# Three of sixteen states a tile turned by TensorE and multiplied with C by ScalarE

**Trace summary.** One profiled execution on the slowest core, in us unless ns is written; L12 is line 12 of the kernel. 1 busy time (PEld: TensorE's weight loads), 2 busy tenths in 40 slices (PEclk: granted clock), 3 DMA queues, 4 the chain that ended last, 5 costly groups with the idle time before them and its releaser, 6 DMA issues. The chain is left out here.

```text
span 6705.0 us, 97790 instructions
## 1 busy us (share of the span) xinstructions
PE 5904.4 (88%) x32252; PEld 3656.6 (55%) x32252; DVE 6135.1 (92%) x7735; ACT 4675.2 (70%) x8698; POOL 5335.4 (80%) x4329
## 2 busy tenths in 40 slices
PE   6888888888888888888888888888888869999999
PEld 3555555555555555555555555555555547777776
DVE  6999999999999999999999999999999986666666
ACT  3777777777777777777777777777777753433433
POOL 2999999999999999999999999999999970111100
PEclk8999999999999999999999999999999979999999
DMA  6222222222222222222222222222222212222222
GB/s 263 103 103 103 103 103 103 103 103 103 103 103 103 103 103 103 103 103 103 103 103 103 103 103 103 103 103 103 103 103 103 100 63 69 89 74 88 79 83 71
DMA packets 175200, 681.46 MB, mean 102 GB/s; under 512 B 28044, under 2 KB 28268, under 8 KB 141668
## 3 DMA queue, kind: packets, MB, share of 16 engines
q1 hardware_dynamic: 174692, 675.21, 27.1%
HBM read 502.35 MB, written 153.88 MB: 98 GB/s over the span
## 5 line engine op out<-in xcount | busy, mean ns | idle before, releaser
L938 POOL TENSOR_TENSOR dbx<-u,bb 128x512 f32<-128x512 f32 x3072 | 3819.7, 1274 | 37.7 <-DVE p_da L774 18.6
L774 DVE TENSOR_TENSOR_SCAN p_da<-p_da,state_v,dbx 128x512 f32<-128x512 f32 x2112 | 2621.4, 1274 | 53.0 <-ACT p_da L621 52.9
L621 ACT ACTIVATE p_da<-dt,neg_a 128x512 f32<-128x512 f32 x3072 | 2073.6, 687 | 84.8 <-DVE h L781 9.2
L1072 PEld LDWEIGHTS p_yt<-ident,hc_v 128*128 128x128 f32 x8448 | 1115.4, 152 | 1157.1 <-issue 828.5
L1072 PE MATMUL p_yt<-ident,hc_v 128*128 128x128 f32 x8448 | 1391.9, 295 | 190.3 <-DVE hc_v L790 189.9
L790 DVE TENSOR_TENSOR hc_v<-cc,p_da 128x512 f32<-128x512 f32 x2112 | 1392.0, 666 | 0.0
L947 POOL TENSOR_TENSOR hc_g<-h,cc 128x512 f32<-128x512 f32 x960 | 1221.4, 1272 | 119.8 <-DVE h L781 119.7
L781 DVE TENSOR_TENSOR_SCAN h<-p_da,state_g,dbx 128x512 f32<-128x512 f32 x960 | 1218.4, 1269 | 59.1 <-issue 30.6
L1003 PE MATMUL p_g<-xs,win 128*128 128x512 f32 x2304 | 1171.9, 603 | 73.5 <-ACT zt L573 36.7
L638 ACT ACTIVATE state_v<-p_da 128x1 f32<-128x1 f32 x2112 | 350.9, 166 | 957.2 <-DVE hc_v L790 945.0
L999 PE MATMUL p_g<-xb,cdiag 128*128 128x512 f32 x1536 | 792.6, 624 | 130.6 <-ACT halo L561 130.5
(11 more groups left out here) (155 smaller groups left out, 7288.2 us busy)
## 6 DMA issues: line engine op xcount, KB each, us to landing
bb<-bc_spill SPq DMA_DIRECT2D x128, 1024.0 KB, 10.1
cc<-bc_spill SPq DMA_DIRECT2D x128, 1024.0 KB, 9.9
xc_spill<-xc SPq DMA_DIRECT2D x96, 512.0 KB, 2.6
z_spill<-zt SPq DMA_DIRECT2D x96, 512.0 KB, 3.9
xj<-xc_spill SPq DMA_DIRECT2D x192, 256.0 KB, 4.1
zj<-z_spill SPq DMA_DIRECT2D x192, 256.0 KB, 2.7
cc<-x SPq DMA_DIRECT2D x48, 768.0 KB, 6.0
xc<-in_x SPq DMA_DIRECT2D x33, 768.0 KB, 11.5
```

Source lines behind the costliest of these rows:

```text
L621: nc.scalar.activation(p_da[n % RD][:], dt[:, d % 2, :], ACT.Exp, scale=neg_a[:, d, n:n + 1])\
L774: nc.vector.tensor_tensor_scan(psum, psum, dbx[:, n % RB, :], state_v[:, d, k:k + 1], ALU.mult, ALU.add).then_inc(s_scan, 1)
L938: nc.gpsimd.tensor_tensor(dbx[:, n % RB, :], u[:, d % 2, :], bb[:, n, :], ALU.mult)\
L1072: last = nc.tensor.matmul(p_yt[d % 2][:, b * P:(b + 1) * P], product[:, b * P:(b + 1) * P], ident[:], start=False, stop=n == NS - 1, is_tr ...
```

**Old kernel.**

| | before |
|---|---|
| median of three runs | 6706.06 us (6704.48 to 6706.81) |
| the profiled execution, its own time | 6707.13 us |
| span of its profile | 6705.0 us |
| TensorE matmul (PE) busy | 5904.4 us, 88% |
| TensorE weight load (PEld) busy | 3656.6 us, 55% |
| DVE busy | 6135.1 us, 92% |
| ScalarE (ACT) busy | 4675.2 us, 70% |
| GpSimd (POOL) busy | 5335.4 us, 80% |
| DMA moved | 681.46 MB |

**Computes.**

```python
xb, z = split(norm(x) @ in_proj)            # 384 -> 2 x 768 channels
xc = silu(causal_conv4(xb))
dt, B, C = split(xc @ x_proj)               # 24, 16 and 16 values a token
dt = softplus(dt @ dt_w + dt_b)             # 768 channels
for t in tokens:                            # 16 states n for each channel d
    h[d, n] = exp(dt[d] * A[d, n]) * h[d, n] + dt[d] * xc[d] * B[n]
    y[d] = sum_n h[d, n] * C[n]
y = (y + xc * D) * silu(z)
x1 = x + y @ out_proj
out = x1 + window_attention(norm(x1))
```

**Change tried.** States 4, 7 and 11 of each tile get no product from DVE or GpSimd. Their scans write to `h`, which has seven places in place of five; `turn_state` transposes h with four matmuls into the `p_yt` bank that the tile does not sum in, and ScalarE's `times_ct` multiplies each 128-token block by a column of C (`ct`, C transposed, made once a chunk by `turn_c` and `copy_ct`) while it copies the block to SBUF (`hct`). `turn_back` of the next tile then adds the three products, transposed back, to the turned sum. GpSimd multiplies states 0, 5, 6 and 12, DVE the nine others. DVE's ring `hc_v` has four places (five before), the lags behind the scan are new, the places of the projections, of the normalisation and of the copies in the 96 slots are new, and three of C's sixteen rows are no longer broadcast to all partitions. The waits of `out_step` and of the last output steps follow.

```diff
-BY_POOL = (0, 3, 6, 9, 12)
-BY_DVE = tuple(n for n in range(NS) if n not in BY_POOL)
-NDV, NPL = len(BY_DVE), len(BY_POOL)
-
-RB, RH, RD = 4, 5, 4
-RV, RG = 5, 3
-LAG, LAG_V, LAG_G = 3, 2, 3
+BY_POOL = (0, 5, 6, 12)
+BY_TURN = (4, 7, 11)
+BY_DVE = tuple(n for n in range(NS) if n not in BY_POOL + BY_TURN)
+BY_H = tuple(sorted(BY_POOL + BY_TURN))
+BY_C = tuple(n for n in range(NS) if n not in BY_TURN)
+NDV, NPL, NTN, NHS = len(BY_DVE), len(BY_POOL), len(BY_TURN), len(BY_H)
+LAST_ADDED = max(BY_DVE + BY_POOL)
+
+RB, RH, RD = 4, NHS, 4
+RV, RG = 4, 3
+TURN_STATE_AT, TIMES_CT_AT, KEEP_AT = (8, 9, 13), (8, 12, 14), 13
+LAG, LAG_V, LAG_G = 4, 2, 6
 OUT_BANK = (1, 1, 0)
 
-MEAN_AT, CENTRE_AT, SQUARE_AT = 2, (3, 7, 9), (7, 8, 9)
-VAR_AT, RSTD_AT, NORM_AT = 12, 11, (15, 16, 17)
-OUT_AT, OUT_SLOTS, RESIDUAL_AT = (9, 15, 19), (3, 1, 1), (14, 20, 23)
-IN_AT, IN_SLOTS = (20, 39, 57), (18, 18, 19)
-COPY_LATER, SILU_LATER = 2, (4, 2, 3)
-X_AT, COPY_X_AT, SCALE_AT = (80, 82, 83), 83, (87, 90, 92)
-
-COPY_Y_AT, TURN_AT, GATE_AT = 3, 4, 6
-DT_AT, SOFTPLUS_AT, SKIP_AT, DT_X_AT = 6, 6, 8, 15
+MEAN_AT, CENTRE_AT, SQUARE_AT = 4, (4, 7, 10), (3, 7, 9)
+VAR_AT, RSTD_AT, NORM_AT = 11, 10, (14, 15, 17)
+OUT_AT, OUT_SLOTS, RESIDUAL_AT = (7, 12, 18), (4, 4, 3), (11, 17, 24)
+IN_AT, IN_SLOTS = (22, 41, 59), (18, 18, 19)
+COPY_LATER, SILU_LATER = 0, (9, 6, 3)
+X_AT, COPY_X_AT, TURN_C_AT, COPY_CT_AT, SCALE_AT = (78, 80, 81), 82, 85, 86, (88, 89, 93)
+
+COPY_Y_AT, TURN_AT, GATE_AT = 1, 5, 6
+DT_AT, SOFTPLUS_AT, SKIP_AT, DT_X_AT = 6, 6, 12, 12
 
 
...
+CC_ROWS = len(BY_C)
...
-        state_g = sb("state_g", [P, ND, NPL])
+        state_h = sb("state_h", [P, ND, NHS])
+        ct = sb("ct", [P, 2, NT, NS])
+        hct = sb("hct", [P, NTN, NT, P])
...
             def load_c(q, k):
-                src = bc_d[q, NS + 4 * k:NS + 4 * k + 4, :].rearrange("(o n) t -> o n t", o=1).to_broadcast([P, 4, CH])
-                sp.dma_start(cc[:, 4 * k:4 * k + 4, :], src).then_inc(s_cl[k], 16)
+                these = [n for n in BY_C if n // 4 == k]
+                at, count = BY_C.index(these[0]), len(these)
+                src = bc_d[q, NS + these[0]:NS + these[0] + count, :].rearrange("(o n) t -> o n t", o=1)
...
                 act.wait_ge(s_hcv, m * NDV + k + 1 + C_HCV)
                 nc.scalar.activation(state_v[:, d, k:k + 1], p_da[n % RD][:, CH - 1:CH], ACT.Copy).then_inc(s_stv, 1)
 
+            def copy_ct(q):
+                act.wait_ge(s_ctm, q + 1)
+                if q > 1:
+                    act.wait_ge(s_ht, (q - 1) * (ND * NTN) + NTN)
+                turned = p_g[1][:, 0:NT * 64].rearrange("p (b c) -> p b c", c=64)
+                nc.scalar.activation(ct[:, q % 2], turned[:, :, 32 + NS:64], ACT.Copy).then_inc(s_ct, 1)
+
+            def times_ct(i, d, n):
+                m, k = i * ND + d, BY_TURN.index(n)
+                act.wait_ge(s_tm, m * NTN + k + 1)
+                if k == 0:
+                    act.wait_ge(s_yb, m + 1 + C_ONE)
+                if d == 0 and k == 0:
+                    act.wait_ge(s_ct, i + 1)
+                for b in range(NT):
+                    last = nc.scalar.activation(hct[:, k, b, :], p_yt[(d + 1) % 2][:, b * P:(b + 1) * P], ACT.Copy,
+                                                scale=ct[:, i % 2, b, n:n + 1])
+                last.then_inc(s_ht, 1)
...
+            copy_ct(0)
...
+                        if n in TIMES_CT_AT:
+                            times_ct(i, d, BY_TURN[TIMES_CT_AT.index(n)])
                         if n < NS - RD:
                             decay(i, d, n + RD)
...
+                    if n in BY_POOL:
+                        dve.wait_ge(s_hcg, m * NPL + BY_POOL.index(n) + 1)
+                    elif m:
+                        dve.wait_ge(s_tm, (m - 1) * NTN + BY_TURN.index(n) + 1)
+                    dve.wait_ge(s_stg, m + C_ONE)
+                    nc.vector.tensor_tensor_scan(h[:, k, :], psum, dbx[:, n % RB, :], state_h[:, d, k:k + 1],
                                                  ALU.mult, ALU.add).then_inc(s_scan, 1)
 
             def times_c(i, d, n):
@@ -787,15 +828,13 @@
                 dve.wait_ge(s_hvf, m * NDV + k + 1)
                 if d == 0 and n == min(k for k in BY_DVE if k // 4 == n // 4):
                     dve.wait_ge(s_cl[n // 4], i * 16 + 16)
-                nc.vector.tensor_tensor(hc_v[:, (m * NDV + k) % RV, :], cc[:, n, :], p_da[n % RD][:], ALU.mult)\
+                nc.vector.tensor_tensor(hc_v[:, (m * NDV + k) % RV, :], cc[:, BY_C.index(n), :], p_da[n % RD][:], ALU.mult)\
                     .then_inc(s_hcv, 1)
 
-            def keep_state(i, d, k):
-
-                n = BY_POOL[k * RH + RH - 1]
-                dve.wait_ge(s_scan, (i * ND + d) * NS + n + 1 + C_SCAN)
-                nc.vector.tensor_reduce(state_g[:, d, k * RH:(k + 1) * RH], h[:, :, CH - 1:CH], AX.X, ALU.max)\
-                    .then_inc(s_stg, 1)
+            def keep_states(i, d):
+
+                dve.wait_ge(s_scan, (i * ND + d) * NS + BY_H[-1] + 1 + C_SCAN)
+                nc.vector.tensor_reduce(state_h[:, d, :], h[:, :, CH - 1:CH], AX.X, ALU.max).then_inc(s_stg, 1)
 
...
-                        if n in BY_POOL and BY_POOL.index(n) % RH == RH - 1:
-                            keep_state(i, d, BY_POOL.index(n) // RH)
+                        if n == KEEP_AT:
+                            keep_states(i, d)
                         if i == 0 and d * NS + n == AFFINE_AT[0]:
...
+            pool.sem_inc(s_hcg, NPL)
 
             def dt_x(i, d):
                 m, r = i * ND + d, d % 2
@@ -944,7 +983,7 @@
                 pool.wait_ge(s_hgf, m * NPL + k + 1)
                 if d == 0 and n == min(k for k in BY_POOL if k // 4 == n // 4):
                     pool.wait_ge(s_cl[n // 4], i * 16 + 16)
-                nc.gpsimd.tensor_tensor(hc_g[:, (m * NPL + k) % RG, :], h[:, k % RH, :], cc[:, n, :], ALU.mult)\
+                nc.gpsimd.tensor_tensor(hc_g[:, (m * NPL + k) % RG, :], h[:, BY_H.index(n), :], cc[:, BY_C.index(n), :], ALU.mult)\
                     .then_inc(s_hcg, 1)
 
             pool.wait_ge(s_w, 16 * N_LOADS)
@@ -959,10 +998,15 @@
 
                         if n >= LAG and n - LAG in BY_POOL:
                             times_c(i, d, n - LAG)
+                        if n < LAG and i + d > 0 and n - LAG + NS in BY_POOL:
+                            times_c(*((i, d - 1) if d > 0 else (i - 1, ND - 1)), n - LAG + NS)
                         if n == DT_X_AT and (d < ND - 1 or i + 1 < NCH):
                             dt_x(*((i, d + 1) if d < ND - 1 else (i + 1, 0)))
 
             chunks(pool, body)
+            for n in range(NS - LAG, NS):
+                if n in BY_POOL:
+                    times_c(NCH - 1, ND - 1, n)
...
-                    pe.wait_ge(s_xd, i + 1)
+                    pe.wait_ge(s_ct, i + 1)
...
+                pe.wait_ge(s_ht, m * NTN + NTN)
...
                     product, used = hc_v[:, (m * NDV + k) % RV, :], s_hvf
                 else:
                     k = BY_POOL.index(n)
-                    pe.wait_ge(s_hcg, m * NPL + k + 1 + RH)
+                    pe.wait_ge(s_hcg, m * NPL + k + 1 + NPL)
                     product, used = hc_g[:, (m * NPL + k) % RG, :], s_hgf
                 for b in range(NT):
                     last = nc.tensor.matmul(p_yt[d % 2][:, b * P:(b + 1) * P], product[:, b * P:(b + 1) * P],
-                                            ident[:], start=False, stop=n == NS - 1,
+                                            ident[:], start=False, stop=n == LAST_ADDED,
                                             is_transpose=True, skip_group_check=True)
                 last.then_inc(used, 1)
 
...
+                                            ident[:], start=b == 0, stop=m == 0, is_transpose=True,
+                                            skip_group_check=True)
+                for k in range(NTN if m else 0):
+                    pe.wait_ge(s_ht, (m - 1) * NTN + k + 1 + NTN)
+                    for b in range(NT):
+                        last = nc.tensor.matmul(p_yt[(d + 1) % 2][:, b * P:(b + 1) * P], hct[:, k, b, :],
+                                                ident[:], start=False, stop=k == NTN - 1, is_transpose=True,
+                                                skip_group_check=True)
+                last.then_inc(s_yb, 1)
+
+            def turn_c(q):
+
+                pe.wait_ge(s_xd, q + 1)
+                for b in range(NT):
+                    last = nc.tensor.matmul(p_g[1][:, b * 64:(b + 1) * 64], xd[:, b * P:(b + 1) * P],
+                                            ident[0:64, 0:64], start=True, stop=True, is_transpose=True)
+                last.then_inc(s_ctm, 1)
+
+            def turn_state(i, d, n):
+
+                m, k = i * ND + d, BY_TURN.index(n)
+                pe.wait_ge(s_scan, m * NS + n + 1 + C_SCAN)
+                if m + 1 < NCH * ND:
+                    pe.wait_ge(s_dt, m + 2)
+                else:
```

(38 more changed lines are left out.)

**Predicted.** DVE and GpSimd were taken to bound the scan tile together. With no engine above 26.3 us, a tile of 27.0 us was taken, 0.85 us less in about 190 tiles, 160 us: 6545 us, range 6450 to 6690.

**After the run.** Change in run time: -1.6%.

The changed kernel takes 6597.35 us (6597.32 to 6599.81, 4 runs) beside 6705.8 us for the kernel before on the same chip: the ratio is 0.9839, with a 95% interval of 0.9822 to 0.9856, so 108.5 us less. It lies inside the forecast range; the forecast itself, 6545 us, had half as much again (160 us). DVE's last scan starts at 5479.8 us before and at 5372.3 us after, so the scan layer ends near 5500 us and not near 5700, and nearly the whole gain lies in it. The last 1095 us of both spans hold the same work: DVE is busy for 731 and 732 us of them, TensorE for 1078 and 1077.

What follows compares the result with a forecast made beforehand.

Steps and rivals of the forecast that it cites:

- That both bounds had to fall: Scan tile: DVE (27.3 us busy of 27.85) and GpSimd (27.1) bound it together; both falling by nearly the same lets it shrink.
- DVE's and GpSimd's terms: Per scan tile: DVE loses two products, about 1.2 us, to 26.1; GpSimd loses one 1.23 us instruction, to 25.9.
- The idle time: Scan tile taken as 27.0 us, not 26.6, as all four engines are close to the limit and DVE's idle time should grow.
- TensorE's term: Per scan tile: 12 more 128x128 transposes at 0.16 us each, 2.0 us, so busy time goes from 24.3 to 26.3 us.
- ScalarE's term: Per scan tile: 12 products of 128 columns at 0.27 us, 3.2 us, less two state copies: 21.8 becomes 24.7 us.
- DVE's idle time for decays: DVE's idle time for ScalarE's decays in the scan layer, 13.6 us in 50 tiles on one row, should grow.
- TensorE's waits at the shared bank: Three waits a tile for ScalarE make DVE's idle time grow by over 1.6 us, about 6780 us; slower 0.15.

**Why the prediction was right, and where it missed.**

**Main cause of the outcome.** DVE and GpSimd bounded the scan tile together, 27.34 and 27.09 us busy of 27.85, and the change took 1.1 to 1.2 us from both. That relief alone, made in the kernel before by cutting two of DVE's products and one of GpSimd's to one column, is worth 128 us. With the relief in the changed kernel's places, lags, rings and choice of states, and without the turned path (transpose, ScalarE's product, transpose back), the kernel took 6486.4 us, 219 us under before; which of these four brings the other 90 us is not shown. The turned path takes 111 us of the 219 back, which leaves the measured 108.5 but for a microsecond. Most of what it takes back is ScalarE's: with one 512-column product in place of four of 128 columns for each turned state (three of the four blocks then get the wrong column of C) the changed kernel took 6510.3 us instead of 6597.4, and DVE's wait for decays fell from 131.6 to 61.7 us.

**That both bounds had to fall** was right. With only DVE's two products cut to one column, the kernel before gained 21.6 us: GpSimd stayed at 27.09 us busy a tile, and 71 of the 150 us in which DVE's scans stood (1000 to 5000 us) lay in waits that ended just after one of GpSimd's factors was done. With one product of GpSimd cut too it gained 128 us. GpSimd's product cut alone was not run; DVE's 27.34 us of work leave it at most 0.51 us of the tile.

**DVE's and GpSimd's terms** held: DVE forecast at 26.1 us a tile and measured at 26.22, GpSimd at 25.9 and 25.88.

**The idle time** is the term that was mis-sized, and it is most of the 52 us that were missed (0.2 us in 190 tiles, 40 us). The forecast let DVE's idle time grow by 0.4 us a tile to 0.9 and took a tile of 27.0 us; it grew by 0.60 to 1.11, and the tile took 27.33. Three waits make it up in the trace: 54 us more for ScalarE's decays, 41 more for TensorE's mean and 19 for the output projection.

**TensorE's term** was too large: 2.0 us a tile more was forecast for twelve more transposes (24 for the turned path, less twelve of the three products that DVE and GpSimd no longer make), and busy time rose by 0.78 (24.29 to 25.07). The forecast's price of 0.16 us each was the busy time of scattered groups of four with their tails. The twelve that turn the products back run in one row and took 0.123 us each (215.1 us for 1752), so that all transposes together rose by 1.08 us a tile (843.5 us in 71.8 tiles, 939.1 in 73.2). The matmuls of dt_w became shorter by their records, 802 to 640 ns, and gave 0.32 of it back.

**ScalarE's term** was near for the new products, 0.27 us each against 0.284, and too large in the sum (24.7 against 24.16). The forecast said that DVE's idle time for decays would grow, and it did. What it did not see is that this load would count for more than TensorE's. It named TensorE's waits at the shared bank as the way to a slower kernel. Those waits came, over 100 us of TensorE behind ScalarE's products in 300 to 5500 us, but they are not what DVE waited for: with the wide product on ScalarE they grew (103 to 126 us before the transposes of h) while the kernel gained 87 us. And with three quarters of the new transposes left out the kernel gained just 34 us, and DVE's wait for decays went only from 131.6 to 123.7.

The fixed part of each ScalarE instruction is why cutting one product into four matters. One product of 128 columns lasts 373 ns and one of 512 lasts 683 ns, four times the columns for 1.8 times the time; four of 128 one after the other take 1.14 us (654.1 us for 2304 of them). The Trainium skill, ScalarE: Activation LUTs, under "What ACT_TABLE_LOAD costs", gives 186 ns plus 0.833 ns a column, 93 ns more for a column operand, and an overlap of 93 ns back to back. By these figures one product would be an estimated 386 and 706 ns, and the trace agrees within 4%. Four one after the other would be an estimated 1.27 us; the trace has 1.14, so that two neighbours overlap by 119 ns here.

**The new places as such.** The forecast's sum gave them no term, nor the new lags and rings, and no reason for that; so that 0.85 us a tile came near is in part luck, as relief alone in the old arrangement brought 128 us and not some 220. The places bring no gain by themselves: the kernel before with its old split and only the new places took 6818.7 us, 114 us more. The same places with the lighter split and no turned path gave 6486.4 us, while the lighter load in the old places, lags, rings and states gave 6576.1. So the arrangement and the split belong together; which part of it is worth what stays open. DVE's wait for the mean, which TensorE now makes in the very slot in which DVE wants it, is the same with and without the turned path (41.7 and 42.6 us), so it comes with the places.

**What to carry to other kernels.**

Where two engines are both within 3% of the length of a tile, relief of one alone is worth little (22 us here, 128 with both), so look at the second before moving work. When work goes to an engine that feeds the bound one, look at its longest uninterrupted block and not only at its sum: ScalarE was busy for 24.2 us of 27.3, and still all of DVE's waits for decays in 1000 to 5000 us lay around the 4.6 us of two silus with their table loads. A product cut into four pays the fixed part of the instruction four times; 1.36 us of ScalarE a tile were worth 87 us here.

**What the runs showed of the hardware.**

TensorE's granted clock differed between the kernels, and more work on TensorE did not lower it. The mean in 3000 to 5000 us, of the two levels 1.2 and 2.4 GHz as a share of the upper:

| kernel | transposes a tile | TensorE busy, us of 2000 | granted clock |
|---|---|---|---|
| changed, no turned path | 60 | 1732.55 | 0.91 |
| changed, a quarter of the new transposes | 66 | 1714.34 | 0.95 |
| before | 72 | 1744.36 | 0.93 |
| changed | 84 | 1834.73 | 0.96 |
| changed, wide product on ScalarE | 84 | 1839.49 | 0.97 |

The kernels with 84 transposes have the highest clock, but the one with 66 lies above the one with 72, and it has the least busy time of all. So neither the number of transposes nor the busy time orders them, and what does stays open. The time of a 512-column matmul with the input weights, 2000 to 3400 us, without the turned path and with it:

```profile
L1041 PE MATMUL p_g<-xs,win 128*128 128x512 f32 x608 | 315.7, 638 | 0.0
```

```profile
L1047 PE MATMUL p_g<-xs,win 128*128 128x512 f32 x635 | 319.1, 597 | 0.0
```

The kernel before, at 0.93, took 603 ns in the same stretch. The Trainium skill, TensorE: Matmul & The Clock Gate, in "Part 4: PE-mode transpose", says that transposes don't count as work for the clock in the way that matmuls do. These runs neither bear that out nor refute it: twelve or 24 more transposes a tile went with a higher clock in some pairs and not in others, and where they stand among the matmuls changed with their number.

The two table loads around the silus take 1.28 us each, and the next instruction starts within 0.1 us of their end (2542.34, then 2543.64). The Trainium skill, ScalarE activation tables: per-element evaluation and per-set limits, under "What a function is on this engine", gives 1283 ns for a table load; the trace agrees, with a mean of 1283 ns.
